# Seven expert tiles a step, two-bank score operations, a turned attention result, and tables of all experts for the last tiles

**Trace summary.** One profiled execution on the slowest core, in us unless ns is written; L12 is line 12 of the kernel. 1 busy time (PEld: TensorE's weight loads), 2 busy tenths in 40 slices (PEclk: granted clock), 3 DMA queues, 4 the chain that ended last, 5 costly groups with the idle time before them and its releaser, 6 DMA issues.

```text
span 733.3 us, 19409 instructions
## 1 busy us (share of the span) xinstructions
PE 612.5 (84%) x6820; PEld 498.0 (68%) x6820; DVE 477.0 (65%) x1355; ACT 449.2 (61%) x808; POOL 397.8 (54%) x449
## 2 busy tenths in 40 slices
PE   1588998998799999989999999899998875776620
PEld 0365776766678887868787878687877653666620
DVE  1345777778766867786767787977775745445441
ACT  2366787877678787867787878677747241333210
POOL 2010264264444545363577676757677776567673
PEclk9998999999999999999999999999999979899875
DMA  3257335154534544444354555454545464899941
GB/s 107 98 208 272 121 120 191 50 172 156 156 102 131 146 136 140 146 105 143 115 157 148 166 151 167 131 148 137 164 146 158 139 165 137 250 306 262 296 133 57
DMA packets 99711, 114.24 MB, mean 156 GB/s; under 512 B 11552, under 2 KB 65440, under 8 KB 99616
## 3 DMA queue, kind: packets, MB, share of 16 engines
q1 hardware_dynamic: 77760, 69.01, 31.9%
q10 hardware_dynamic: 13664, 27.21, 10.7%
q0 software_dynamic: 8192, 16.79, 7.6%
HBM read 68.54 MB, written 44.43 MB: 154 GB/s over the span
## 4 chain that ended last, share of the span: by engine, by line
PE 66%; DVE 12%; DMA 6%; issue 5%; ACT 5%; POOL 4%; SPq 2%; POOLq 0%; ACTq 0%; DVEq 0%
PE ps L1196 7%; PE ps L1118 7%; PE ps L1104 7%; PE ps L1320 4%; PE ps L1143 4%; PE ps L1313 4%; PE ps L1259 4%; DMA xr<-xbin 4%; PE ps L1322 4%; PE ps L1241 4%; PE ps L1249 3%; PE ps L1188 3%; PE ps L1173 2%; PE ps L1271 2%; PE ps L1216 2%
## 5 line engine op out<-in xcount | busy, mean ns | idle before, releaser
L510 POOL DMA_INDIRECT xbin<-xs,idx x128 | 126.8, 990 | 49.7 <-issue 34.1
L983 DVE TENSOR_REDUCE smax<-ps 128x8 f32<-128x512 f32 x128 | 87.4, 683 | 56.2 <-PE ps L1196 56.2
L529 POOL DMA_INDIRECT yg<-ybin,idy x96 | 93.6, 975 | 28.8 <-issue 22.7
L1019 DVE TENSOR_TENSOR x<-ps,wt 128x512 f32<-128x512 f32 x99 | 67.9, 686 | 54.3 <-PE ps L1303 31.9
L616 ACT ACTIVATE prT<-ps 128x512 f32<-128x512 f32 x128 | 76.0, 594 | 32.8 <-PE ps L1104 32.7
L714 ACT ACTIVATE xc<-ps 128x256 f32<-128x256 f32 x99 | 37.8, 383 | 88.0 <-PE ps L1271 45.2
L988 DVE TENSOR_TENSOR pr<-ps,smax 128x512 f32<-128x512 f32 x128 | 88.5, 692 | 4.4
L537 POOL TENSOR_TENSOR yr<-x 128x256 f32<-128x256 f32 x69 | 50.3, 731 | 71.8 <-DVE x L1019 71.0
L468 POOL TENSOR_TENSOR ve<-mv,eps_s 128x4 f32<-128x4 f32 x32 | 6.3, 198 | 152.0 <-DVE mv L856 152.0
L1104 PE MATMUL ps<-cst,pr 128*128 128x128 f32 x512 | 80.6, 280 | 2.4 <-ACT prT L616 2.4
L720 ACT ACTIVATE hb<-ps,wt 128x256 f32<-128x256 f32 x99 | 46.8, 473 | 54.6 <-PE ps L1313 45.1
(11 more groups left out here) (131 smaller groups left out, 1253.4 us busy)
## 6 DMA issues: line engine op xcount, KB each, us to landing
wt<-in_wcat SPq DMA_DIRECT2D x75, 320.5 KB, 3.1
xbin<-zero ACTq DMA_DIRECT2D x8, 2304.0 KB, 12.4
xr<-xbin SPq DMA_DIRECT2D x99, 128.0 KB, 2.7
ybin<-yr SPq DMA_DIRECT2D x99, 128.0 KB, 3.2
wt<-in_wcat ACTq DMA_DIRECT2D x24, 320.5 KB, 4.7
xin<-in_x SPq DMA_DIRECT2D x16, 256.0 KB, 3.9
cT<-in_ctxT SPq DMA_DIRECT2D x16, 256.0 KB
part<-in_x SPq DMA_DIRECT2D x16, 256.0 KB, 3.9
```

What stands on the lines that cost most here:

```text
L510: pool.indirect_dma_start(out=xbin[GROUP_OF[r] % 2], out_offset=bass.IndirectOffsetOnAxis(ap=idx[:, r, j // 2, i:i + 1], axis=0), in_=xs[: ...
L529: pool.indirect_dma_start(out=gathered(c)[:, j // 2, i, :], out_offset=None, in_=ybin[GROUP_OF[c]], in_offset=bass.IndirectOffsetOnAxis(ap ...
L983: dve.reduce_max(smax[:, r, :], s4, AX.X).then_inc(v_max, 1)
L1019: dve.tensor_tensor(x32[:, t % 2, :, :, :], ps[:, bank_x2(SLOT_OF[t]), :].rearrange("p (k a d) -> p k a d", k=2, a=TP), b32(t), ALU.add).t ...
```

**Starting point.**

| what | value |
|---|---|
| median of 3 runs (lowest, highest) | 733.67 us (732.16, 740.0) |
| profiled execution, its span | 735.14 us, 733.3 us |
| TensorE (PE) busy | 612.5 us, 84% of the span |
| VectorE (DVE), ScalarE (ACT), GpSimd (POOL) busy | 477.0, 449.2, 397.8 us |
| mean granted TensorE clock | 0.949 of full |
| moved by DMA | 114.24 MB, mean 156 GB/s |
| chain that ended last | PE 66%, DVE 12%, DMA 6%, issue 5%, ACT 5%, POOL 4% |

**Task.**

```python
def _L0_xattn_ref(q, k, v, mask, wq, bq, wk, bk, wv, bv, wo, bo):
    qh = _split_head(q @ wq.T + bq) * D_HEAD ** (-0.5)
    kh = _split_head(k @ wk.T + bk)
    vh = _split_head(v @ wv.T + bv)
    scores = jnp.einsum('bhqd,bhkd->bhqk', qh, kh)
    scores = jnp.where(mask[:, None, :, :], -1e+20, scores)
    weights = jax.nn.softmax(scores, axis=-1)
    ctx = jnp.einsum('bhqk,bhkd->bhqd', weights, vh)
    ...
    return ctx @ wo.T + bo

def _L0_ffn_ref(x, gate_w, w1, b1, w2, b2, w3, b3, sw1, sw2, sw3):
    ...
    scores = jax.nn.softmax(logits.astype(jnp.float32), axis=-1)
    top_vals, idx = jax.lax.top_k(scores, K)
    weights = jnp.take_along_axis(scores, idx, axis=1).astype(x.dtype) * ROUTE_SCALE
    xs = xt[:, None, :] * weights[:, :, None]
    y = jnp.zeros_like(xt)
    for e in range(E):
        mask = (idx == e).astype(x.dtype)
        h = jax.nn.silu(jnp.einsum('tkd,hd->tkh', xs, w1[e]) + b1[e])
        x2 = jnp.einsum('tkh,dh->tkd', h, w2[e]) + b2[e]
        x3 = jnp.einsum('tkd,hd->tkh', xs, w3[e]) + b3[e]
        y = y + jnp.sum(x2 * x3 * mask[:, :, None], axis=1)
    z = jax.nn.silu(xt @ sw1.T) * (xt @ sw2.T) @ sw3.T
    return (y + z).reshape(B, S, D)

x = x + jnp.tanh(g_xattn[0]) * _L0_xattn_ref(_layernorm(x), ctx_1024, ctx_1024, mask_BxSxS2_bk1, ...)
x = x + jnp.tanh(g_ffn[0]) * _L0_ffn_ref(_layernorm(x), ...)
```

**Change tried.** The number of tile slots in a step goes from six to seven, the groups become 4, 4, 3, 3 and 2 chunks (99 tiles as before), and the order within a step is written anew for every engine. VectorE's two score operations take both PSUM banks at once (1024 elements a partition). The attention result is turned by 16 matrix products of 64 x 64 straight into the order in which one product for each 128 tokens applies the output weights; before it was turned by four transposes of 128 x 128, and sixteen products with zero-padded weights followed. After the last step, later tiles load only w1 and b1 (129 columns); w3, w2, b3 and b2 of all experts are loaded once into the space of the queries, and each tile reads its part at an offset held in a register.

```diff
-GROUPS = [(0, 4), (4, 8), (8, 12), (12, 15), (15, 16)]
-FIRST_SLOT = -6
-GATHER_AFTER = (1, 2, 2, 2, 2, 2)
+GROUPS = [(0, 4), (4, 8), (8, 11), (11, 14), (14, 16)]
+FIRST_SLOT = -2
+GATHER_AFTER = (1, 1, 1, 1, 1, 2, 2)
...
-SLOTS = 6
+SLOTS = 7
...
+ROWS_LOADED, WEIGHTS_LOADED, STORED = done(SLOTS * (STEPS - 1) + 5), done(SLOTS * (STEPS - 1) + 6), done(SLOTS * (STEPS - 1) - 1)
...
+        b_all = qexp[:, 0, :, :, :].rearrange("p b g s -> p (b g s)").rearrange("p (k e) -> p k e", k=2)
+        w_all = qexp[:, 1, :, :, :].rearrange("p b g s -> p (b g s)").rearrange("p (k e) -> p k e", k=2)
...
+            sp.wait_ge(p_s, at(NC, CB, 0))
+            sp.dma_start(b_all, b_rows.rearrange("(k e) -> k e", k=2).partition_broadcast(P)).then_inc(s_table, 16)
+            sp.dma_start(w_all, w_rows.rearrange("p (k e) -> p k e", k=2)).then_inc(s_table, 16)
...
             def o_t(n):
                 act.wait_ge(p_ot, n + 1)
...
-                o = ps[:, M1, :].rearrange("f (i j q) -> f i j q", j=J, q=S)
-                for j in range(J):
-                    last = act.activation(oT[:, :, j, :], o[:, :, j, :], ACT.Identity, bias=bv_s[:, j:j + 1])
-                last.then_inc(a_ot, 1)
+                act.activation(oT[:, :], ps[:, M1, :], ACT.Identity, bias=bv_s[:, 0:1]).then_inc(a_ot, 1)
...
             def weights_load(t):
...
-                act.dma_start(wt[:, t % WRING, :], wcat[bass.ds(row, P), :]).then_inc(s_wt[t % WRING], 16)
+                act.dma_start(wt[:, t % WRING, 0:LAST_ROW], wcat[bass.ds(row, P), 0:LAST_ROW]).then_inc(s_wt[t % WRING], 16)
...
-            def scores(m, u, r):
-
-                s4 = ps[:, SC1 if r else SC0, :].rearrange("q (a k) -> q a k", k=S)
-                dve.wait_ge(p_s, at(m, CB, 2 * u + r + 1))
-                dve.reduce_max(smax[:, r, :], s4, AX.X).then_inc(v_max, 1)
...
+            def scores(m, u):
+                s4 = ps[:, SC0:SC1 + 1, :].rearrange("q r (a k) -> q (r a) k", k=S)
+                dve.wait_ge(p_s, at(m, CB, 2 * u + 2))
+                dve.reduce_max(smax[:, :], s4, AX.X).then_inc(v_max, 1)
...
+                dve.tensor_tensor(pr[:, u, :, :, :].rearrange("q r g (p k) -> q (r g p) k", k=S), s4, bc(smax[:, :], 2, S),
                                   ALU.subtract).then_inc(v_sub, 1)
...
+            def tile_last_x3_x2(t):
+                g = tile_group(t)
+                j = t - FIRST_TILE[g]
+                row = dve.value_load(table[0:1, g, 1, j:j + 1], min_val=0, max_val=(E - 1) * P)
+                dve.wait_ge(p_x2, t + 1)
+                dve.wait_ge(v_mul, t - 1 - SUMMED)
+                dve.tensor_tensor(x32[:, t % 2, :, :, :], ps[:, bank_x2(t), :].rearrange("p (k a d) -> p k a d", k=2, a=TP),
+                                  bc(b_all[:, :, bass.ds(row, P)], 2, TP), ALU.add).then_inc(v_x32, 1)
...
             def o_t(n):
                 pe.wait_ge(v_norm, at(n, 2, 2))
...
-                for i in range(CT):
-                    last = pe.transpose(ps[:, M1, P * i:P * i + P],
-                                        on[:, 2 * i:2 * i + 2, :].rearrange("q b f -> q (b f)"), ident)
+                for b in range(CB):
+                    for j in range(J):
+                        rows = slice(S * j, S * j + S)
+                        last = pe.matmul(ps[rows, M1, S * b:S * b + S], on[rows, b, :],
+                                         cst[rows, C_IDENT + S * j:C_IDENT + S * j + S], start=True, stop=True)
                 last.then_inc(p_ot, 1)
 
             def attn_out(n):
                 pe.wait_ge(a_ot, n + 1)
...
                 for i in range(CT):
-                    for j in range(J):
-                        for half in range(2):
-                            last = pe.matmul(ps[S * half:S * half + S, M1, P * i:P * i + P], oT[:, i, j, :],
-                                             wo_s[:, half, j, :], start=(j == 0), stop=(j == J - 1))
+                    last = pe.matmul(ps[:, M1, P * i:P * i + P], oT[:, P * i:P * i + P], wo_s[:, :], start=True, stop=True)
                 last.then_inc(p_ao, 1)
...
-            def tile_second(q):
-                t = TILE_AT[q]
+            def tile_second(t):
+                if t == WEIGHTS_LOADED:
+                    pe.wait_ge(s_table, 32)
+                if t >= WEIGHTS_LOADED:
+                    g = tile_group(t)
+                    j = t - FIRST_TILE[g]
+                    row = pe.value_load(table[0:1, g, 1, j:j + 1], min_val=0, max_val=(E - 1) * P)
...
+                if t < WEIGHTS_LOADED:
+                    down = [w3(t), w2(t)]
+                else:
+                    down = [w_all[:, k, bass.ds(row, P)] for k in range(2)]
```

More of the change, by code:

```diff
@@ L110, in at @@
     return chunk * per_chunk + k
[L113 to L120, removed]
+STEPS = NC + 3
 def live(c):
@@ L276, in build @@
             (bo_s[:, :], bo.partition_broadcast(P)), (gate_s[:, :], gateT)]
-        back_loads += [(wo_l[S * h:S * h + S, :, :], woT) for h in range(2)]
-        back_loads += [(bv_s[S * h:S * h + S, :], bv) for h in range(2)]
+        back_loads += [(wo_l[:, :], woT), (bv_s[:, :], bv)]
         shared_loads = [(sw1_s[:, :, :], sw1T), (sw2_s[:, :, :], sw2T), (sw3_s[:, :, :], sw3T)]
@@ L394, in step @@
                         sp.dma_start(dst, src).then_inc(s_shared, 16)
-                if q - 2 in TILE_AT:
-                    rows_load(TILE_AT[q - 2])
-                if q - 1 in TILE_AT:
-                    weights_load(TILE_AT[q - 1])
+                if q - 7 in TILE_AT:
+                    tile_store(TILE_AT[q - 7])
+                if q in TILE_AT:
+                    weights_load(TILE_AT[q])
+                if q - 6 in TILE_AT:
+                    tile_store(TILE_AT[q - 6])
+                if q - 1 in TILE_AT:
+                    rows_load(TILE_AT[q - 1])
+                for c in COMBINE_AT.get(s - 2, []):
+                    store(c)
+                if q + 1 in TILE_AT:
+                    weights_load(TILE_AT[q + 1])
+                if q - 5 in TILE_AT:
+                    tile_store(TILE_AT[q - 5])
+                if q + 2 in TILE_AT:
+                    weights_load(TILE_AT[q + 2])
+                if q in TILE_AT:
+                    rows_load(TILE_AT[q])
+                if q + 1 in TILE_AT:
+                    rows_load(TILE_AT[q + 1])
                 if live(s + 1):
@@ L402, in step @@
                     load_ctx(s)
[L403 to L412, removed]
+                if q + 3 in TILE_AT:
+                    weights_load(TILE_AT[q + 3])
+                if q - 4 in TILE_AT:
+                    tile_store(TILE_AT[q - 4])
+                if q + 2 in TILE_AT:
+                    rows_load(TILE_AT[q + 2])
+                if q + 4 in TILE_AT:
+                    weights_load(TILE_AT[q + 4])
+                if q + 3 in TILE_AT:
+                    rows_load(TILE_AT[q + 3])
                 if live(s + 1):
                     load_x(s + 1)
[L415 to L434, removed]
                 if q - 3 in TILE_AT:
@@ L443, in _ @@
                 sp.dma_start(dst, src).then_inc(s_back, 16)
-            for s in range(STEPS):
+            for s in range(STEPS - 1):
                 step(s)
[L446 to L450, removed]
+            sp.wait_ge(p_s, at(NC, CB, 0))
+            sp.dma_start(b_all, b_rows.rearrange("(k e) -> k e", k=2).partition_broadcast(P)).then_inc(s_table, 16)
+            sp.dma_start(w_all, w_rows.rearrange("p (k e) -> p k e", k=2)).then_inc(s_table, 16)
+            step(STEPS - 1)
+            rows = ROWS_LOADED
+            for t in range(STORED, TILES):
+                while rows < min(t + 6, TILES):
+                    rows_load(rows)
+                    rows += 1
+                tile_store(t)
+                for c in late_chunks(t):
                     store(c)
-            tile_store(TILE_AT[LAST_SLOT])
-            for c in late_chunks(LAST_SLOT):
-                store(c)
             for c in range(NC):
@@ L540, in step @@
                 c0, c2, c3, q = s, s - 2, s - 3, SLOTS * s
+                if live(c3):
+                    rstd2(c3)
+                if q - 7 in TILE_AT:
+                    tile_out(TILE_AT[q - 7])
+                if q - 6 in TILE_AT:
+                    tile_out(TILE_AT[q - 6])
+                if q - 5 in TILE_AT:
+                    tile_out(TILE_AT[q - 5])
+                for c in COMBINE_AT.get(s - 1, [])[:1]:
+                    gather(c, 2)
                 if live(c2):
                     keep(c2)
[L543 to L550, removed]
                 for c in COMBINE_AT.get(s - 1, [])[:1]:
@@ L585, in _ @@
                 pool.memset(ones[:, :, :, pair, DH], 1.0).then_inc(s_pset, 1)
-            pool.wait_ge(s_pset, 8)
+            pool.wait_ge(s_pset, 7)
             for s in range(STEPS):
                 step(s)
[L589 to L594, removed]
+            for t in range(MULTIPLIED, SUMMED):
+                tile_out(t)
+            for k in sorted(COMBINE_AT):
```

(219 more changed lines are left out.)

339 lines of the change are left out of this document (117 added, 222 removed).

**Predicted.** TensorE was taken to bound the steps with tiles, DMA the tail after the last step. The sum was 733.7 - 33 + 10 + 3 - 8, about 706, taken as 709 us, range 690 to 731.

**Effect.** New time over old: 1.0282, so slower.

| | before | after |
|---|---|---|
| median (lowest to highest) | 736.84 us (732.16 to 742.98) | 758.24 us (755.34 to 760.24) |
| ratio, 95% interval | | 1.0282 [1.0188, 1.0376] |
| span of the profiled execution | 733.3 us | 756.1 us |
| TensorE, VectorE, ScalarE, GpSimd busy | 612.5, 477.0, 449.2, 397.8 us | 611.6, 459.5, 469.0, 404.2 us |
| moved by DMA | 114.24 MB | 111.56 MB |

The change made the kernel 2.8% slower. TensorE is busy as long as before, so what was added is time in which it stands idle. Busy time by stretch of the kernel after, in the columns of the earlier trace rows: a stretch of the steps, and two of the tail.

What follows compares the result with a forecast made beforehand.

Steps and rivals of the forecast that it cites:

- 33 us saved in the tail: After the last step: the tail's tiles were to fall from 75 to 42 us, minus 33 in the sum.
- the tail's tiles: After the last step: 28 tiles at 2.76 us, DMA-bound, some 75 us; the 21 left were to take about 42 us.
- 16 gathers behind the last: After the last tile: 16 gathers at 1.24 us each with the issue; this end was to stay near 30 us.
- a tile's pace: In the tail: 2.76 us a tile before; with lighter weight loads TensorE's own work, some 2 us, was the floor.
- The seventh tile: In the steps: seven tiles moved in from the tail at about 1.8 us each, 13 us, perhaps 10; plus 10 taken.
- The attention products: In the steps: output product from 31.5 us to a quarter or half, turning from 11.1 to near 19.3; minus 8 net.
- The strongest way against the forecast: TensorE waits 3 us more in each of 12 steps, tables delay rows 5 us: near 747 us; slower given 0.09.

**Why the prediction was wrong.**

The main cause: the change made the steps and their drain 32 us longer, and the tail behind them could give back only 9 us, because GpSimd's row of gathers, not DMA alone and not TensorE, sets how long the tail lasts. The prediction had forecast 709 us against 733.7, with 33 us saved in the tail; measured were 758.2 us against 736.8.

- **The tail was sized by the wrong engine.** This is the step that failed. The prediction took the tail's tiles, 75 us for 28 of them, as DMA-bound and let them fall to 42 us with 16 gathers behind the last. But chunks 7 to 15 are all gathered behind the last scatter in GpSimd's fixed order: 72 gathers (nine chunks of 8), each starting 1.25 us after the one before (0.94 us and 0.30 us of issue), 90 us in sum. In the trace this row takes 102.4 us before the change and 93.4 us after it, nearly the floor. So the most that any faster tile could give was about 12 us. Two runs show it: with the tables taken out of the changed kernel the last tile came 11.8 us later, the last gather 1.3 us later, and the time was 759.3 us against 758.2; with 32 late gathers left out it was 737.5 us. The Trainium skill says on the page Perfetto Trace Analysis, section DMA Instruction — SWDGE (GPSIMD), that such a bar ends when descriptors are made, not when the data have moved. This trace agrees: each bar lasts about 0.95 us, and the last gather's data are followed in the chain for 2.57 us from its start.
- **That DMA filled the tail was true, and worth little.** In stretches of 20 us from 640 to 700 us the queues were 99%, 92% and 83% busy before the change, 46%, 83% and 84% after it, and a tile's pace fell from about 2.7 us to 2.3 us (26 tiles from 652 to 711 us), where 2 us was forecast; without the tables it was 2.7 us again. But in the kernel before, tiles and gathers were nearly level: with 32 late gathers left out of it, it was 14 to 16 us faster, not the 40 us that these gathers take. A faster tile alone could therefore free little. What the tail did give back, 9 us, does not come from the tables: the row of gathers takes 93.0 us without them.
- **The seventh tile was sized about right.** It was put at 10 us in all, for seven tiles moved into the steps; six fewer are left behind the last scatter, 26 against 32. A full step grew from 35.4 to 36.7 us, and with six tiles in the new order it took 35.5: 1.2 us. Over nine steps between the sixth and the fifteenth query projection the seventh slot cost 8 to 11 us. The tail seems to have given some of it back: with six of these tiles left to the tail, in a run that also had longer waits ahead of it, the row of gathers took 100.3 us, 6.9 more, and waited 4.8 and 3.1 us for a tile's product.
- **The attention products gave nothing that can be seen.** 8 us were forecast. TensorE's busy time for them fell by 6.7 us, but a full step of six tiles is as long as before (35.5 and 35.4 us): TensorE is busy 0.3 us less in it and idle 0.4 us more. No run had the products without the new order.
- **The new order was put down as a small risk.** The strongest way against the forecast was 3 us more in each of twelve steps, ending near 747 us. That was the right kind of loss. With six tiles a step in the new order the same nine steps took 332.4 us, against 317.0 before: 15.4 us, the largest part of what the steps lost. Some of it is in steps without any tile, which grew from 28.7 to 30.9 us with TensorE busy for 26.7 us in both. More is at the ends of groups, where VectorE works through small operations for the tile table for 5.3 us (563.5 to 568.8 us at one of them). The kernel before has the same operations, but there the first shared product stands ahead of them, and TensorE's longest waits for a shared product came to 10.3 us in all, four times; in the changed kernel it stands behind them, and they came to 20.7 us, five times. Such a wait costs more than itself: behind one of 4.2 us TensorE ran at the lower level of its clock (0.50 granted from 339 to 342 us).
- **Moving those waits did not remove them.** With the shared product ahead of the table the time was 751.7 us, with the table still further back 756.8 us; TensorE then waited 23.7 us in all for the scores, or 21.7 us for the sum of the shared expert's output. So neither of two other places for the table brought the time back, and its place alone does not explain the loss.
- **What stays open.** From the last query projection to the first late gather the changed kernel takes 9.8 us more. The trace has 3.8 us of it as GpSimd waiting for a tile's sum ahead of the gathers, and in this stretch TensorE waits 7.4 us for the shared product, against 1.3 us before; no run took this apart, nor the 15 us of the new order into its pieces. Nor was it tried to move gathers from the tail into the steps, which is where these runs point.

**What to carry to other kernels.**

Before a stretch is called bound by the unit that is busiest in it, count what each in-order engine still has to do behind its last dependent instruction, and price the row: here 72 gathers at 1.25 us outlasted everything that the change made faster. Work moved out of such a tail into full steps is paid there in full (8 to 11 us here) and can give back no more than the row had waited for it (some 7 us here, by one run). And where an in-order engine has a long piece to run, moving that piece within the order may only rename the wait.

**What was not expected of the hardware.**

One tile more in a full step cost 1.2 us (35.5 to 36.7 us), although TensorE's busy time in the step rose by 1.6 us (35.03 to 36.64 us): the rest went into the 0.44 us that it had stood idle with six tiles. VectorE's maximum over 1024 elements took 1217 ns against 683 ns over 512, so joining two banks saved about 150 ns for each pair; its total busy time fell by 17.5 us, and a full step of six tiles became no shorter.
